# Zero products in TensorE's waits of the second half, and the LSTM cell turned on TensorE in 17 of 64 steps

### Which function is being tuned?

```python
def step(carry, x_t):
    h, c, attn = carry
    gates = concat([x_t, attn]) @ W_ih.T + b_ih + h @ W_hh.T + b_hh
    i, f, g, o = split(gates, 4)
    c = sigmoid(f) * c + sigmoid(i) * tanh(g)
    h = sigmoid(o) * tanh(c)
    attn = attend(h)        # scores over 64 keys, softmax, context, tanh(concat([ctx, h]) @ Wout.T + b_out)
    return (h, c, attn), attn
...
x = x + L1_xattn(layernorm(x))     # the recurrence above ("lstm" in the kernel)
x = x + L1_ffn(layernorm(x))       # mixer: router, 8 experts and a shared one
x = x + L2_xattn(layernorm(x))     # mLSTM: gated attention, with a norm by heads
x = x + L2_ffn(layernorm(x))       # quantised products with a short convolution
x = x + L3_xattn(layernorm(x))     # sampled attention
x = x + L3_ffn(layernorm(x))       # mixer, two experts of eight
```

### What was edited?

In the 17 steps of FOLDED, TensorE makes the cell from the two products of VectorE (l_uv): for each of the two terms and four groups of 32 rows, l_uv is the stationary operand and a small identity (for the second term times 0.5) the moving one, so that the transposed sum lands in PSUM, where ScalarE reads it for its tanh. VectorE drops its transpose of the cell in these steps and still writes the cell for the next step. Two zero products stand ahead of the eight and one behind them, where four stood. For the second half, zero products are added in the norms (with a bank of their own for two of them), ahead of the mixer's turned weights and its first spread weight, after the first scores of the mLSTM, and in its ffn after the transposes of the input.

```diff
--- before.py
+++ after.py
@@ -57,7 +57,7 @@
     "keys": [("wk", 128, R * 32), ("wq", 128, R * 32), ("bk", 128, R), ("bq", 128, R)],
     "attn": [("wv", 128, R * 32), ("wo", 128, 4 * 128), ("bv", 128, R), ("bo", 128, 1)],
     "ffn": [("u1", 128, RANK), ("v1", RANK, FF), ("u2", 128, FB * RANK), ("v2", RANK, D), ("b1", 128, FB), ("b2", 128, 1)],
-    "setup": [("b_ih", 128, 512), ("b_hh", 128, 512), ("l_wq", 128, 128), ("wout_c", 128, 128), ("b_out", 128, 128),
+    "setup": [("b_ih", 128, 512), ("b_hh", 128, 512), ("l_wq", 128, 128), ("wout_c", 128, 128), ("b_out", 128, 128), ("turn", 128, 2 * B),
               ("rowmask", 2, 4 * 32), ("colmask", 2, T + 1), ("rowsel", 128, B)],
     "lstm": [("w_x", 128, 512), ("w_a", 128, 512), ("w_h", 128, 512), ("wout_h", 128, 128)],
     "moe1": [("router1", 128, E), ("up1", 128, E * HID), ("gate1", 128, E * HID), ("down1", 128, E * HID),
@@ -156,15 +156,15 @@
                 return 11
             return 7 + 5 * c + which
 
-        def ln_tensor(pe, h, n, src, cols, centre="centre", mean="mean", zeros=(0, 0, 0)):
+        def ln_tensor(pe, h, n, src, cols, centre="centre", mean="mean", zeros=(0, 0, 0), bank=2):
             nc.tensor.matmul(ps[:, LNB, 0:cols], v[centre], src, start=True, stop=True).then_inc(ln_centred, 1)
             yield h + 1
-            l_fill(zeros[0])
+            l_fill(zeros[0], bank)
             nc.tensor.matmul(ps[:, LNB, 256:256 + cols], v[mean], ln_q[:, 0:cols], start=True, stop=True).wait_op(ln_squared, n + 1, GE).then_inc(ln_var, 1)
-            l_fill(zeros[1])
+            l_fill(zeros[1], bank)
             if zeros[2]:
                 pe.wait_ge(ln_std, n + 1)
-                l_fill(zeros[2])
+                l_fill(zeros[2], bank)
 
         ln_log, ln_logs = sem("ln_log"), itertools.count(1)
         table_of = sb("table_of", [128, 16])
@@ -705,6 +705,7 @@
         w_x, w_a, w_h = [v[k].rearrange("p (j n) -> p j n", j=4) for k in ("w_x", "w_a", "w_h")]
         L_SETUP, L_SCALED = 8, 6
         L_CQ_BANK, L_CW_BANK = 6, 5
+        FOLDED = (2, 3, 5, 16, 19, 20, 22, 24, 27, 45, 53, 54, 57, 58, 60, 61, 62)
         L_TOTAL, FILL, FILL_BEFORE, FILL_AFTER = 72, 384, 4, 3
 
         def l_gpsimd(pool):
@@ -766,6 +767,8 @@
         ctxt = [ps[:, bank, 256:288] for bank in GATES]
         total = ps[:, SC, L_TOTAL:L_TOTAL + 1]
 
+        cell = [ps[:, bank, 304:304 + B] for bank in GATES]
+
         def gates_of(t):
             return ps[:, GATES[t % 2], 0:128]
 
@@ -802,7 +805,19 @@
             part = PART_AT.get(t + 1)
             if t + 1 < T and part is None:
                 l_gates_x(t + 1)
-            l_fill(SHORT.get(3 * t, 0) if pending(3 * t) else BEFORE.get(t, FILL_BEFORE))
+            if t in FOLDED:
+                l_fill(2)
+                pe.wait_ge(l_o_ready, t + 1)
+                for term in range(2):
+                    for j in range(4):
+                        rows = slice(32 * j, 32 * j + 32)
+                        mm = nc.tensor.matmul(cell[t % 2][rows], l_uv[rows, term, :], v["turn"][rows, cut(term, B)], start=term == 0, stop=term == 1)
+                        if term == j == 0:
+                            mm.wait_op(l_uv_ready, t + 1, GE)
+                mm.then_inc(l_ct_ready, 1)
+                l_fill(1)
+            else:
+                l_fill(SHORT.get(3 * t, 0) if pending(3 * t) else BEFORE.get(t, FILL_BEFORE))
             for j in range(4):
                 nc.tensor.matmul(score[32 * j:32 * j + 32], l_rowmask[:, cut(j, 32)], l_colmask[:, :], start=True, stop=False)
             meanwhile(3 * t)
@@ -844,7 +859,8 @@
         def l_step_vector(dve, t, meanwhile):
             nc.vector.scalar_tensor_tensor(l_uv[:, :, :], l_tt[:, 0:2, :], 1.0, l_tt[:, 2:5:2, :], ALU.add, ALU.mult).wait_op(l_tanh_ready, t + 1, GE).then_inc(l_uv_ready, 1)
             nc.vector.scalar_tensor_tensor(l_tt[:, 4, :], l_uv[:, 1, :], 0.5, l_uv[:, 0, :], ALU.mult, ALU.add).wait_op(l_uv_ready, t + 1, GE).then_inc(l_cell_ready, 1)
-            nc.vector.transpose(l_ct[:, :], l_tt[:, 4, :]).wait_op(l_cell_ready, t + 1, GE).then_inc(l_ct_ready, 1)
+            if t not in FOLDED:
+                nc.vector.transpose(l_ct[:, :], l_tt[:, 4, :]).wait_op(l_cell_ready, t + 1, GE).then_inc(l_ct_ready, 1)
             begin(nc.vector.transpose(l_ot[:, :], l_tt[:, 3, :]).wait_op(l_o_ready, t + 1, GE))
             dve.wait_ge(v_step, counts["v"])
             nc.vector.scalar_tensor_tensor(l_h, l_ot[:, 0:B], 1.0, l_tc[:, :], ALU.add, ALU.mult).wait_op(l_tc_ready, t + 1, GE).then_inc(l_h_ready, 1)
@@ -860,7 +876,7 @@
         def l_step_scalar(act, t, meanwhile):
             nc.scalar.activation(l_tt[:, 0:3, :].rearrange("p a b -> p (a b)"), gates_of(t)[:, 0:96], ACT.Tanh, scale=0.5).wait_op(l_gates_ready, t + 1, GE).then_inc(l_tanh_ready, 1)
             nc.scalar.activation(l_tt[:, 3, :], gates_of(t)[:, 96:128], ACT.Tanh, scale=0.5).then_inc(l_o_ready, 1)
-            nc.scalar.activation(l_tc[:, :], l_ct[:, 0:B], ACT.Tanh, scale=0.5).wait_op(l_ct_ready, t + 1, GE).then_inc(l_tc_ready, 1)
+            nc.scalar.activation(l_tc[:, :], cell[t % 2] if t in FOLDED else l_ct[:, 0:B], ACT.Tanh, scale=0.5).wait_op(l_ct_ready, t + 1, GE).then_inc(l_tc_ready, 1)
             meanwhile(3 * t)
             nc.scalar.activation(l_p[:, :], score, ACT.Exp, bias=l_nmax[:, :], accum_out=l_sum[:, :]).wait_op(l_max_ready, t + 1, GE).then_inc(l_exp_ready, 1)
             meanwhile(3 * t + 1)
@@ -935,6 +951,7 @@
                 return v[kind + "1"][:, HID * e + 128 * k:HID * e + 128 * k + 128]
 
             def turn():
+                l_fill(3)
                 pe.wait_ge(mx_weights, n + 1)
                 for i in range(tiles_):
                     mm = nc.tensor.matmul(ps[0:E, LNB, 64 + size * i:64 + size * i + size], mx_wtok[0:size, i, 0:E], mx_ident[0:size, 0:size],
@@ -1454,6 +1472,8 @@
                         mm.then_inc(l5_qk, 1)
 
             scores(0)
+            if c == 1:
+                l_fill(2, 6)
             yield u["abs"]
             scores(1)
             yield u["series"]
@@ -1645,6 +1665,8 @@
                 mm = nc.tensor.transpose(ps[0:size, 4, cut(i, D)], b6_xn[:, cut(i, size)], ident)
             mm.then_inc(b6_x_turned, 1)
             yield u["turn"]
+            if c == 1:
+                l_fill(3, 7)
             pe.wait_ge(b6_xq_ready, c + 1)
             for i in range(PAIRS):
                 mm = nc.tensor.transpose(ps[:, 5, cut(i, size)], b6_xq[0:size, i, :], ident[0:size, 0:size])
@@ -2066,7 +2088,7 @@
                 if c == 0:
                     yield from lnc_tensor(pe, u[stage], ln_index(c, which), src, cols, *weights, groups=NH if which == 2 else 1)
                 else:
-                    yield from ln_tensor(pe, u[stage]["at"], ln_index(c, which), src, cols, *weights, zeros={0: (2, 2, 0), 4: (1, 3, 5)}.get(which, (0, 0, 0)))
+                    yield from ln_tensor(pe, u[stage]["at"], ln_index(c, which), src, cols, *weights, zeros=((2, 2, 0), (1, 1, 4), (1, 2, 2), (1, 2, 2), (1, 3, 5))[which], bank=7 if which in (2, 3) else 2)
 
             yield from norm("norm4", 0, x_bt[:, :, a0:a1], na)
             if c == 0:
@@ -2368,6 +2390,7 @@
     return {
         "ident": eye, "centre": eye - np.float32(1 / D), "mean": np.full((128, 128), 1 / D, np.float32),
         "rowmask": rowmask.reshape(2, -1), "colmask": colmask, "rowsel": rowsel,
+        "turn": np.concatenate([np.tile(np.eye(32, B, dtype=np.float32), (4, 1)), np.tile(np.float32(0.5) * np.eye(32, B, dtype=np.float32), (4, 1))], 1),
         "rank": np.tile(np.arange(E, 0, -1, dtype=np.float32), (128, 1)),
         "headmean": head / np.float32(DH), "headcentre": eye - head / np.float32(DH), "heads": head[:, ::DH],
         "tri": tri, "causal": (tri - 1) * np.float32(BIG), "reset": reset,
```

### Where does the old version spend its time?

One profiled execution on the slowest core, in us unless ns is written; L12 is line 12 of the kernel. 1 busy time (PEld: TensorE's weight loads), 2 busy tenths in 40 slices (PEclk: granted clock), 3 DMA queues, 4 the chain that ended last, 5 costly groups with the idle time before them and its releaser, 6 DMA issues.

```text
span 475.4 us, 16854 instructions; the slowest of 8 cores (465.4 to 475.4 us)
## 1 busy us (share of the span) xinstructions
PE 390.0 (82%) x7068; PEld 253.8 (53%) x7068; DVE 266.4 (56%) x1054; ACT 161.4 (34%) x594; POOL 57.2 (12%) x183
## 2 busy tenths in 40 slices
PE   4768889879888889899998888888889657775897
PEld 3554455444545445566655555445777544452575
DVE  0533644565665566677755665665553565353654
ACT  2053342332444332333333233344233343263111
POOL 1460104222111000124012002000000000000000
PEclk9876985895999997999998779995995656785899
DMA  5501332323320000000000000000000000000000
GB/s 130 181 2 42 96 111 77 107 84 104 89 77 3 3 3 3 3 2 3 3 4 3 1 3 3 3 3 1 2 1 1 3 1 1 0 4 0 1 2 11
DMA packets 4107, 13.94 MB, mean 29 GB/s; under 512 B 576, under 2 KB 704, under 8 KB 4032
## 3 DMA queue, kind: packets, MB, share of 16 engines
q1 hardware_dynamic: 4032, 12.87, 9.5%
HBM read 12.73 MB, written 0.13 MB: 27 GB/s over the span
## 4 chain that ended last, share of the span: by engine, by line
PE 49%; DVE 26%; ACT 16%; issue 7%; DMA 1%; SPq 0%; DVEq 0%; ACTq 0%
PE ps L792 6%; PE ps L798 5%; PE ps L810 4%; ACT l_p L865 4%; PE ps L831 4%; DVE l_pt L854 3%; ACT l_tt L861 3%; DVE l_uv L845 3%; DVE l_ct L847 3%; ACT l_tc L863 2%; DVE l_nmax L852 2%; DVE l_tt L846 2%; DVE l_hm L850 2%; PE ps L305 2%; PE ps L1079 2%
## 5 line engine op out<-in xcount | busy, mean ns | idle before, releaser
L792 PE MATMUL ps<-l_fill 128*128 128x384 bf16 x278 | 74.0, 377 | 2.1 <-DVE b_h L1701 1.1
L792 PEld LDWEIGHTS ps<-l_fill 128*128 128x128 bf16 x278 | 24.2, 107 | 26.6 <-issue 18.1
L865 ACT ACTIVATE l_p<-ps,l_nmax 128x65 f32<-128x65 f32 x64 | 20.3, 317 | 51.9 <-DVE l_nmax L852 51.7
L845 DVE SCALAR_TENSOR_TENSOR l_uv<-l_tt 128x64 f32<-128x64 f32 x64 | 14.3, 224 | 36.3 <-ACT l_tt L861 36.2
L810 PE MATMUL ps<-l_cq,l_hm 128*4 128x64 f32 x512 | 20.2, 233 | 14.0 <-DVE l_hm L850 11.7
L868 ACT ACTIVATE l_y<-ps,l_rcp 128x32 f32<-128x32 f32 x64 | 18.4, 288 | 39.1 <-PE ps L831 36.8
L861 ACT ACTIVATE l_tt<-ps 128x96 f32<-128x96 f32 x64 | 16.1, 251 | 44.6 <-PE ps L798 44.6
L798 PE MATMUL ps<-pack_lstm,l_attn 128*4 128x128 f32 x504 | 27.6, 294 | 3.5 <-DVE l_attn L857 2.1
L815 PE MATMUL ps<-pack_lstm,l_hm 128*32 128x128 f32 x512 | 29.1, 302 | 0.0
L776 PE MATMUL ps<-pack_lstm,xn 128*4 128x128 f32 x512 | 28.6, 300 | 0.3 <-DVE xn L192 0.3
L787 PE MATMUL ps<-pack_lstm,l_hm 128*4 128x128 f32 x504 | 28.4, 300 | 0.0
(11 more groups left out here) (397 smaller groups left out, 827.7 us busy)
## 6 DMA issues: line engine op xcount, KB each, us to landing
pack_moe<-in_moe SPq DMA_DIRECT2D x16, 433.0 KB, 3.4
pack_mid<-in_mid SPq DMA_DIRECT2D x2, 485.5 KB, 4.0
pack_mid<-in_mid SPq DMA_DIRECT2D x2, 485.0 KB, 4.2
pack_lstm<-in_lstm SPq DMA_DIRECT2D x1, 832.0 KB, 5.7
pack_setup<-in_setup SPq DMA_DIRECT2D x1, 802.5 KB, 5.1
pack_keys<-in_keys SPq DMA_DIRECT2D x1, 528.0 KB, 7.1
pack_attn<-in_attn SPq DMA_DIRECT2D x1, 520.5 KB, 7.9
pack_first<-in_first SPq DMA_DIRECT2D x1, 448.0 KB, 3.6
```

The source lines that it names most:

```text
L792: nc.tensor.matmul(ps[:, bank, 128:128 + FILL], l_fill16[:, 0:128], l_fill16[:, 0:FILL], start=True, stop=True)
L845: nc.vector.scalar_tensor_tensor(l_uv[:, :, :], l_tt[:, 0:2, :], 1.0, l_tt[:, 2:5:2, :], ALU.add, ALU.mult).wait_op(l_tanh_ready, t + 1, G ...
L865: nc.scalar.activation(l_p[:, :], score, ACT.Exp, bias=l_nmax[:, :], accum_out=l_sum[:, :]).wait_op(l_max_ready, t + 1, GE).then_inc(l_exp ...
```

### How long did it take before?

| what | value |
|---|---|
| time, median of 3 runs | 475.69 us (475.63 to 478.03) |
| profiled execution: time, span | 476.99 us, 475.4 us (slowest of 8 cores, 465.4 to 475.4) |
| TensorE busy | 390.0 us (82%) |
| VectorE busy | 266.4 us (56%) |
| ScalarE busy | 161.4 us (34%) |
| GpSimd busy | 57.2 us (12%) |
| chain that ended last, by engine | PE 49%, DVE 26%, ACT 16%, issue 7%, DMA 1% |
| zero products (L792) | x278, 74.0 us, 377 ns mean |
| transposes of the cell (L847) | x64, 40.7 to 323.5 us |

### What did the forecast say?

It took one serial chain through all engines to set the LSTM stage's pace. 475.7 less 2.5 (recurrence) and 3.5 (clock) gives 469.7 us, 8 times in 10 between 463 and 475.5.

### Did it help?

Faster: a run takes 1.3% less time than it did.

The changed kernel takes 469.44 us (median of 5 runs, 469.02 to 472.59) where the kernel before takes 476.43 us: a ratio of 0.987, 95% interval 0.983 to 0.991. It is faster, by about 7 us.

A forecast was written before the change was run, and what follows sets the result against it.

The forecast's parts named there:

- The first term: Recurrence, 17 steps: shorter serial chain gives about 0.19 us a step, 3.2 us in all, taken as 2.5 us.
- the second: Granted clock in the second half: less than half of 8 us counted, 3.5 us net, about 1 us lost to zero products.
- the clock in the mLSTM of the second half: Window 360 to 370 us, TensorE busy throughout at 0.50 clock: 5 us go if zero products hold 2.4 GHz.
- The mixer of the second half: New zero products listed in the gap at the mixer's start; no gain of its own stated.
- The norm and ffn behind the mLSTM: Parts of 380 to 410 us: some 3 us more if the zero products hold 2.4 GHz there.
- The folded steps: 17 recurrence steps: eight small fp32 products replace multiply-add and transpose, 0.28 us for 0.47, about 0.19 us a step.
- The failed term: Folded step: eight small fp32 products with two handovers of about 0.03 us, estimated at 0.28 us.
- a step that had the wrong sign: Folded step's tanh: ScalarE reading PSUM, one reason for taking 2.5 us instead of 3.2 over 17 steps.
- The rival that would have made it slower: Fewer zero products in 17 steps: half clock for two or three more 10 us stretches, about 479 us; slower 0.10.

### Why was the prediction right in the time and missed in its terms?

The forecast was 469.7 us, a gain; measured were 469.44 us and a ratio of 0.987 (0.983 to 0.991). The sum was 475.7 us, less 2.5 for the recurrence and 3.5 for the clock. The first term was too large (1.6 us measured), the second too small (5.7 us in the profiled executions, some 4 with the mean over all five of the changed kernel), and the kernel before came out at 476.43 us beside the changed one. These errors partly cancel, so that the forecast lies within 0.3 us of the time is luck.

- **The main cause, the clock in the mLSTM of the second half: right, and larger than counted.** The forecast said that this stretch, TensorE busy for 10 us at 0.50 of full clock, would give 5 us if zero products in the gap ahead of it held 2.4 GHz, and of the 8 us that it saw in all for the clock it counted less than half. Over the cores the stretch fell from 26.0 to 21.6 us in the mean, 4.4 of the 7.3 us that a core's span lost in one profiled execution of each kernel. With the eight zero products there (six in the norm ahead of it, two behind its first scores) added alone to the old kernel the stretch took 21.1 to 21.6 us on seven of eight cores and the kernel 0.991 of its time (0.988 to 0.994); with those eight taken out of the change, it took 26.2 to 26.4 us on all eight cores. Groups of eight products went from 1.89 to 1.03 us. In the Trainium skill, "TensorE: Matmul & The Clock Gate", section "What's actually happening", the granted clock follows how busy the engine has been recently; the trace agrees between the two kernels, 0.50 without the zero products and 1.00 with them, but not within one: TensorE was busy for all of 10 us at 0.50 before, and in the changed kernel the clock fell right behind 5 us without a gap. Being busy does not by itself bring the clock back or hold it; the measurement decides.
- **What is shown for the kernel's time is less.** The eight zero products alone bring 0.9%. The rest of the change without them brings 0.8% (0.992, 0.990 to 0.994), all added zero products without the folded steps 0.997 (0.993 to 1.001, with the stretch at 25.5 to 25.8 us on three cores), the folded steps alone 0.999, and everything together 0.987, or 0.989 on another chip. The parts do not add up, so the clock in this stretch is the largest term by stages, and how the rest of the gain divides stays open.
- **The mixer of the second half: not named.** The forecast listed its zero products but gave it no gain of its own. Before it was bistable, 21.7 us on four cores and 25.9 to 26.4 on the other four. In the three profiled kernels without its added zero products 17 of 24 cores were slow, in four with them none of 32. The stage went from 23.9 to 22.4 us in the mean. The slow cores gain 3 to 4 us, and the others lose up to 1.1 us, since the zero products lie in their way (21.7 us before, 21.9 to 22.8 after).
- **The norm and ffn behind the mLSTM: too high.** Some 3 us were forecast there. The added zero products lie in the way between the mLSTM and the ffn (+0.7 us), and the ffn, its norm and the sampled attention give back 1.5 us: 0.8 us net. Hardly any of it is due to the zero products put there. These stretches together took 56.5 us before, 55.9 with the mLSTM's eight alone and 55.6 with all; with the ones put there but without the mLSTM's eight they took 57.8.
- **Given back in the last mixer: not foreseen.** It took 33.9 us in the mean before and 34.8 after, with 35 us or close to it on 6 of 8 cores instead of 3, though its instructions are the same. TensorE waits there for routing weights, and the clock fell behind that wait on some cores and not on others. With seven more zero products in the wait seven of eight cores were at 33.2 to 33.8 us. The stage was slow on 19 of 24 cores in three profiled kernels with the mLSTM's zero products and this wait as it was, 9 of 24 in three without, and none of eight with the wait filled, where one core was slow for coming late out of 0.50. What tells the cores apart is known: with the wait unfilled the clock fell on all 29 cores where it had come back to full 0.4 to 1.1 us after the end of the last norm, and on none of the 24 where it had come back earlier. With the wait filled three cores had come back 0.7 to 0.9 us after it, and none fell. So it takes both, the idle wait and a clock that came back late. Why it comes back late on more cores in the changed kernel (6 of 8, before 3) is open.
- **The folded steps: right in kind, mis-sized.** A folded step was to save 0.19 us: 0.47 us for multiply-add and transpose, against an estimated 0.28 us for eight products with their handovers. It saves 0.11 us. From the end of l_uv to the start of l_tc (the tanh) it was 0.50 us and is 0.43, in the median, where 0.47 and 0.28 were counted. The failed term is the 0.28: from the first product to the start of the tanh alone it is 0.37 us, as the eight fp32 products are 16 records. So l_tc starts only 0.07 to 0.08 us earlier. The other 0.03 us is a step that had the wrong sign: reading PSUM was put down as a cost, but the tanh takes 0.17 us instead of 0.20. (The Trainium skill, "VectorE: DVE Perf Modes", section on the TRN2 errata, states fewer fixed cycles for ScalarE from PSUM than from SBUF; the trace agrees.) Of the 17 steps two got slower in the median of the cores: step 20 by 0.06 us on all cores, for a late start of VectorE (0.16 us of the l_hm of that step), and step 16 by 0.15, where four cores took 4.16 us and four 4.7 to 4.9. The recurrence lost 1.6 us in the mean, not 2.5, and the folded steps alone left the kernel at 0.999 of its time (0.995 to 1.003).
- **The rival that would have made it slower** was a clock that falls where folded steps have fewer zero products. It exists in small: steps 30 to 32 take 14.3 to 14.7 us together in the three kernels with folded steps that I compared step by step and 13.8 to 13.9 in the three without. About 0.3 us of that is a late start of VectorE and not clock. Whether the fewer zero products cause the rest was not tested.

### What carries over to other kernels?

A stretch where TensorE is busy all the time at half clock can be worth nearly half its length (three groups of products went from 5.38 to 2.90 us), and a few zero products in the wait ahead of it can buy that: here eight of them, alone, took 4.3 us off the stage in the mean, on most cores and not on all. Zero products elsewhere cost: those ahead of the ffn made it no faster, and lengthened the way to it by 0.7 us. Look for such stretches in windows of clock and busy share, on all cores, since a mean over cores or the slowest core alone hides that a stage has two lengths. Count a handover through TensorE by the time from its first product to the reader's start, not by the busy time of the products, and look whether a later wait that isn't filled gives part of a gain in clock back, since one such wait cost 2.2 us in the stage behind it. One profiled execution of a kernel whose stages have two lengths is not enough to divide a gain of 1% among its parts.

### What did the runs show of the hardware?

The same wait, with the same instructions around it, was followed by a fall of the clock on one core and by none on another: 35.4 and 33.2 us for the last mixer on cores 3 and 4 of one execution. The cores part by when the clock had come back to full, 1.0 us after the end of the last norm on the first and 0.3 us ahead of it on the second; over 53 cores of seven executions this told every fall from every one that did not come. The Trainium skill, "TensorE: Matmul & The Clock Gate", section "What's actually happening", describes the activity monitor as free-running, which fits; no run here shifted the wait alone to test it, but with the wait filled by seven more zero products the three cores with the late return kept 1.00.

Small fp32 products take two VectorE instructions off the chain at a gain of 0.11 us a step. The Trainium skill, "VectorE: DVE Perf Modes", section "Rules for kernel authors", says that VectorE is fastest for a 32x32 transpose. No run here transposes alone on TensorE; the eight products, which also add the two terms, take 0.30 us where VectorE's transpose takes 0.21. TensorE wins here because it takes the multiply-add's place in the chain too, by adding the two terms in PSUM.

At a few steps VectorE starts l_hm 0.2 to 0.3 us late, though l_tc has ended. These are step 38 of the kernel before, without it, and of the changed kernel, with it (core 0, timeline):

```profile
208.78 0.20 ACT L863 ACTIVATE l_tc<-l_ct 128x4 f32<-128x4 f32 x1 [0.68 <-DVE l_ct L847]
...
209.02 0.17 DVE L850 SCALAR_TENSOR_TENSOR l_hm<-l_ot,l_tc 128x4 f32<-128x4 f32 x1 [0.18 <-ACT l_tc L863]
```

```profile
208.92 0.21 ACT L879 ACTIVATE l_tc<-l_ct 128x4 f32<-128x4 f32 x1 [0.68 <-DVE l_ct L863]
...
209.44 0.17 DVE L866 SCALAR_TENSOR_TENSOR l_hm<-l_ot,l_tc 128x4 f32<-128x4 f32 x1 [0.46 <-ACT l_tc L879]
```

Between the end of l_tc and l_hm lie 0.04 us in the first and 0.31 us in the second. It happens on every core at the same steps: 11 before, and 20, 30 and 38 after, also in the kernels with the folded steps and without the eight zero products. So it moves with VectorE's own sequence of instructions, which is shorter by one transpose in each folded step.

The trace does show where it happens. Count the records of VectorE from its first, semaphore records included. The late l_hm is number 188 before the change and numbers 316, 444 and 572 after it: they are 128 apart. The next late one is number 1212, in the last mixer of the changed kernel. It starts 0.45 us after the record before it has ended, where that line takes 0.10 to 0.11 at six other places of the stage:

```profile
449.01 0.68 DVE L1158 SCALAR_TENSOR_TENSOR mx_th<-mx_th,ps 128x512 f32<-128x512 f32 x1
450.14 0.69 DVE L1165 TENSOR_TENSOR mx_hid<-mx_th,ps 128x512 f32<-128x512 f32 x1 [0.46 <-DVE mx_th L1158]
```

All of them stand directly behind a record in which VectorE waits for a semaphore (before l_hm it is `dve.wait_ge(v_step, ...)`), and start 0.42 to 0.45 us after it has begun. The other places of the same count (60, 700, 828 and so on) have no such record right ahead of them, and no late start was found there. This holds in all seven kernels, and none was found elsewhere among the instructions of VectorE that recur at least eight times, on three cores of each. What the engine does there, the trace doesn't say. It cost time on the chain of the recurrence once before the change (0.31 us) and three times after it (0.16, 0.28 and 0.28 us). So about 0.4 us of what the folded steps gained is lost to where the count happens to fall, and an instruction of VectorE more or fewer ahead of a wait moves it. No run here shifts the count alone to gain this back.
